# Moving small VectorE steps of an attention kernel to ScalarE and GpSimd, and reordering its last projection

### Which function is being tuned?

```python
q = (x @ Wq).reshape(h, n, d); k = (x @ Wk).reshape(h, n, d); v = (x @ Wv).reshape(h, n, d)
a = jnp.einsum('hnd,hmd->hnm', q, k) * scale
a = a + adj + adj
a = jnp.where(adj == 0.0, -1000000.0, a)
a = jax.nn.softmax(a, axis=-1)
a = jnp.where(adj == 0.0, 0.0, a)
out = jnp.einsum('hnm,hmd->hnd', a, v).transpose(1, 0, 2).reshape(n, h * d)
x = layernorm(x + out @ Wout)
```

### What does the change do?

There are three edits. The weights of the third pair (reciprocal of the softmax sum times the mask factor) are made by ScalarE in two activations in place of one VectorE operation. The first Z of a pair waits for the high part of x alone, and for its low part ahead of the matmuls that read it. In the last Y, the product of the second row tile and first head comes first of four; ScalarE scales it into staging and GpSimd adds it to acc, where VectorE did both in one operation.

```diff
@@ -128,7 +128,7 @@
     o_ps, o_hi_ready, o_lo_ready = sem("o_ps"), sem("o_hi_ready"), sem("o_lo_ready")
     sums_joined, denom_ready, rdenom_ready, weight_ready = (
         sem("sums_joined"), sem("denom_ready"), sem("rdenom_ready"), sem("weight_ready"))
-    y_ps, y_added = sem("y_ps"), sem("y_added")
+    y_ps, y_added, y_scaled, second_added = sem("y_ps"), sem("y_added"), sem("y_scaled"), sem("second_added")
     stats_ready, moments_ready, std_ready, rstd_ready, normed = (
         sem("stats_ready"), sem("moments_ready"), sem("std_ready"), sem("rstd_ready"), sem("normed"))
     stored = sem("stored")
@@ -250,7 +250,7 @@
         return ps[:, 2 * s + h, 0:d]
 
     def last_y_no(s, h):
-        return 2 * LAST + 2 * s + h
+        return 2 * LAST + {(1, 0): 0, (0, 0): 1, (0, 1): 2, (1, 1): 3}[s, h]
 
     block = ctx.enter_context(nc.Block())
 
@@ -469,12 +469,14 @@
             p = i // CP
             f = fill("z", i, h)
             claim(f, 0)
-            pe.wait_ge(xn_lo_ready, p + 1)
+            pe.wait_ge(xn_hi_ready, p + 1)
             pe.wait_ge(p_hi_ready, tile_no(i, h) + 1)
             for at, t in enumerate(halves_of(f)):
                 if at:
                     claim(f, 1)
                 for a in range(2):
+                    if a and not at and i % CP == h == 0:
+                        pe.wait_ge(xn_lo_ready, p + 1)
                     for s in range(ST):
                         z_product(i, h, t, a, 0, s, start=a == s == 0, stop=False)
 
@@ -576,22 +578,23 @@
             pe.wait_ge(wo_lo_ready, H)
             pe.wait_ge(evicted, fill("z", ITEMS - 1, 1) + 1)
             pe.wait_ge(o_lo_ready, LAST + 1)
-            for h in range(2):
-                for a, b in ((0, 0), (0, 1), (1, 0)):
-                    last_y_product(0, h, 0, a, b, start=a == b == 0, stop=False)
+            for a, b in ((0, 0), (0, 1), (1, 0)):
+                last_y_product(1, 0, 0, a, b, start=a == b == 0, stop=False)
+            for a, b in ((0, 0), (0, 1), (1, 0)):
+                last_y_product(0, 0, 0, a, b, start=a == b == 0, stop=False)
             for b in range(2):
-                last_y_product(1, 0, 0, 0, b, start=b == 0, stop=False)
+                last_y_product(0, 1, 0, 0, b, start=b == 0, stop=False)
             pe.wait_ge(o_hi_ready, LAST + 2)
-            for h in range(2):
+            for s in (1, 0):
                 for b in range(2):
-                    last_y_product(0, h, 1, 0, b, start=False, stop=False)
-            last_y_product(1, 0, 0, 1, 0, start=False, stop=False)
+                    last_y_product(s, 0, 1, 0, b, start=False, stop=False)
+            last_y_product(0, 1, 0, 1, 0, start=False, stop=False)
             last_y_product(1, 1, 0, 0, 0, start=True, stop=False)
             pe.wait_ge(o_lo_ready, LAST + 2)
-            for h in range(2):
-                last_y_product(0, h, 1, 1, 0, start=False, stop=True).then_inc(y_ps, 1)
+            for s in (1, 0):
+                last_y_product(s, 0, 1, 1, 0, start=False, stop=True).then_inc(y_ps, 1)
             for a, b in ((0, 0), (0, 1), (1, 0)):
-                done = last_y_product(1, 0, 1, a, b, start=False, stop=a == 1)
+                done = last_y_product(0, 1, 1, a, b, start=False, stop=a == 1)
             done.then_inc(y_ps, 1)
             for e, a, b in ((0, 0, 1), (0, 1, 0), (1, 0, 0), (1, 0, 1), (1, 1, 0)):
                 done = last_y_product(1, 1, e, a, b, start=False, stop=e == a == 1)
@@ -892,6 +895,7 @@
         cut_z(i, 0)
         cut_xn(LAST)
         cut_z(i, 1)
+        make_weights(LAST - 1)
         high_p(BY_DVE, 0)
         exps(BY_DVE, 0)
         cut_o(LAST - 1)
@@ -914,6 +918,11 @@
         cut_wo(LAST, 1)
         for t in range(T):
             cut_last_o(t)
+
+        act.wait_ge(y_ps, last_y_no(1, 0) + 1)
+        act.wait_ge(weight_ready, LAST + 1)
+        act.wait_ge(xn_lo_ready, PAIRS)
+        act.activation(staging[:, 0:d], y_last(1, 0), ACT.Copy, scale=weight[:, 0, 1:2]).then_inc(y_scaled, 1)
         for s in range(ST):
             act.wait_ge(moments_ready, s + 1)
             act.activation(std[:, s:s + 1], moments[:, s, 1:2], ACT.Sqrt, bias=eps[:, :]).then_inc(std_ready, 1)
@@ -1044,6 +1053,9 @@
             if i == BY_DVE + 1:
                 cut_wo(LAST, 0)
         cut_wo(LAST, 1)
+        pool.wait_ge(y_scaled, 1)
+        pool.wait_ge(y_added, 2 * ST * LAST)
+        pool.tensor_tensor(acc[:, 1, :], acc[:, 1, :], staging[:, 0:d], ALU.add).then_inc(second_added, 1)
 
     @block.vector
     def _(dve):
@@ -1293,12 +1305,15 @@
         def add_last(s, h):
             dve.wait_ge(y_ps, last_y_no(s, h) + 1)
             dve.wait_ge(weight_ready, LAST + 1)
-            dve.wait_ge(y_added, 2 * ST * LAST + (2 * s + 1 if h else 0))
+            if s:
+                dve.wait_ge(second_added, 1)
+            else:
+                dve.wait_ge(y_added, 2 * ST * LAST + h)
             dve.scalar_tensor_tensor(acc[:, s, :], y_last(s, h), weight[:, h, s:s + 1],
                                      acc[:, s, :], ALU.mult, ALU.add).then_inc(y_added, 1)
 
         def take_stats(s):
-            dve.wait_ge(y_added, 2 * ST * LAST + 2 * s + 2)
+            dve.wait_ge(y_added, 2 * ST * LAST + s + 2)
             dve.bn_stats(stats[:, s, :], acc[:, s, :]).then_inc(stats_ready, 1)
 
         def take_moments(s):
@@ -1317,7 +1332,6 @@
         def normalise():
             add_last(0, 0)
             add_last(0, 1)
-            add_last(1, 0)
             take_stats(0)
             add_last(1, 1)
             take_moments(0)
@@ -1435,7 +1449,6 @@
         reduce_maxes(LAST, 0)
         gather_sums(LAST - 1)
         invert_sums(LAST - 1)
-        make_weights(LAST - 1)
         cut_z(i, 1)
         shift(BY_DVE, 0)
         add_bias(g, 1)
```

### What does the profiler show before the change?

How to read it: one execution, slowest core, us unless ns; L and a number is a source line. 1 busy time by engine, 2 the same in 40 slices (tenths; PEclk the granted TensorE clock), 3 DMA queues, 4 the chain that set the end, 5 groups by cost and what they waited for, 6 DMA issues and landing times.

```text
span 389.9 us, 5752 instructions; the slowest of 8 cores (388.3 to 389.9 us)
## 1 busy us (share of the span) xinstructions
PE 380.7 (98%) x1728; PEld 315.8 (81%) x1728; DVE 276.9 (71%) x363; ACT 164.1 (42%) x192; POOL 185.3 (48%) x113
## 2 busy tenths in 40 slices
PE   7999999999999999999999999999999999999994
PEld 7878888888888888888888888888888887778883
DVE  2889877689687488855747398774728598798664
ACT  4552442363533423653341712835170613577521
POOL 0378852469544516664452704757180702248410
PEclk9999999999999999999999999999999999999998
DMA  7766200010000001020000001021000000001000
GB/s 205 237 205 181 91 0 3 0 54 2 1 0 2 0 2 55 2 81 27 2 0 2 1 0 56 1 83 27 0 2 0 0 2 1 28 1 29 0 0 29
DMA packets 5213, 13.74 MB, mean 35 GB/s; under 512 B 576, under 2 KB 1344, under 8 KB 5184
## 3 DMA queue, kind: packets, MB, share of 16 engines
q1 hardware_dynamic: 4896, 13.11, 11.0%
q10 hardware_dynamic: 288, 0.26, 0.2%
HBM read 13.11 MB, written 0.26 MB: 34 GB/s over the span
## 4 chain that ended last, share of the span: by engine, by line
PE 94%; DVE 2%; DMA 2%; issue 1%; SPq 0%; ACT 0%; DVEq 0%; ACTq 0%
PE ps_ring L465 23%; PE ps_ring L439 22%; PE ps_o L494 21%; PE ps_ring L417 15%; PE ps_ring L429 7%; PE ps_o L558 2%; PE ps_ring L359 2%; DMA logits<-wk_second 2%; PE ps_ring L558 1%; PE ps_o L359 0%; PE ps_ring L398 0%; DVE keymax L1147 0%; DVE z_lo L1215 0%; DVE acc L1297 0%; DVE logits L1131 0%
## 5 line engine op out<-in xcount | busy, mean ns | idle before, releaser
L972 POOL TENSOR_TENSOR logits<-logits,maxes 128x1024 f32<-128x1024 f32 x23 | 54.9, 2410 | 82.4 <-DVE keymax L1147 55.4
L783 ACT ACTIVATE z_hi<-ps_ring 128x1024 fp32r<-128x1024 f32 (+1 forms) x35 | 29.2, 854 | 101.8 <-PE ps_ring L465 101.8
L1115 DVE TENSOR_TENSOR qk_lo<-ps_ring,qk_hi 128x1024 fp32r<-128x1024 f32 (+1 forms) x34 | 34.6, 1031 | 42.5 <-ACT qk_hi L752 42.5
L752 ACT ACTIVATE qk_hi<-ps_ring 128x1024 fp32r<-128x1024 f32 (+1 forms) x34 | 29.0, 870 | 44.5 <-PE ps_ring L429 44.5
L1215 DVE TENSOR_TENSOR z_lo<-ps_ring,z_hi 128x1024 fp32r<-128x1024 f32 (+1 forms) x35 | 34.7, 1008 | 18.1 <-ACT z_hi L783 18.1
L1207 DVE TENSOR_TENSOR p_lo<-logits,p_hi 128x1024 fp32r<-128x1024 f32 x32 | 43.2, 1372 | 4.0 <-ACT logits L773 4.0
L1131 DVE TENSOR_TENSOR logits<-ps_ring,bias 128x1024 f32<-128x1024 f32 (+1 forms) x39 | 39.5, 1028 | 7.0 <-PE ps_ring L439 6.5
L1147 DVE TENSOR_TENSOR keymax<-keymax,logits 128x512 f32<-128x512 f32 x48 | 36.0, 750 | 6.5 <-DVE logits L1131 4.0
L768 ACT ACTIVATE p_hi<-logits 128x1024 fp32r<-128x1024 f32 x32 | 33.8, 1055 | 14.2 <-DVE logits L1202 11.9
L465 PE MATMUL ps_ring<-p_hi,xa_hi 128*128 128x512 f32 x128 | 39.7, 391 | 0.0
L465 PE MATMUL ps_ring<-p_hi,xa_lo 128*128 128x512 f32 x128 | 39.5, 389 | 0.0
(11 more groups left out here) (184 smaller groups left out, 711.8 us busy)
## 6 DMA issues: line engine op xcount, KB each, us to landing
bias<-adj_t SPq DMA_DIRECT2D x4, 512.0 KB, 8.1
wo_raw<-wout SPq DMA_DIRECT2D x8, 256.0 KB, 4.6
logits<-wv SPq DMA_DIRECT2D x4, 512.0 KB, 4.6
staging<-x_n SPq DMA_DIRECT2D x4, 512.0 KB, 5.0
logits<-wk_t SPq DMA_DIRECT2D x3, 512.0 KB, 10.0
staging<-x_t SPq DMA_DIRECT2D x3, 512.0 KB, 4.2
staging<-x_first SPq DMA_DIRECT2D x2, 256.0 KB, 6.7
wo_raw<-wq_t ACTq DMA_DIRECT2D x2, 128.0 KB, 3.3
```

The lines of the kernel that those rows point to most:

```text
L972: pool.tensor_tensor(tile, tile, maxes[:, h, :].unsqueeze(1).to_broadcast([P, WIDE // R, R]), ALU.subtract).then_inc(shifted, 1)
L1115: done = dve.tensor_tensor(lo, ps[:, banks, :].rearrange("p t (h r) -> p t h r", h=2), hi, ALU.subtract)
```

### How long did it take before?

| what | value |
|---|---|
| median of 3 runs | 412.5 us (391.79 to 439.71) |
| the profiled execution: time | 391.71 us |
| the profiled execution: span of the slowest core | 389.9 us |
| spans of the 8 cores | 388.3 to 389.9 us |
| TensorE busy | 380.7 us, 98% of the span |
| VectorE busy | 276.9 us, 71% |
| GpSimd busy | 185.3 us, 48% |
| ScalarE busy | 164.1 us, 42% |
| chain that ended last | TensorE 94%, VectorE 2%, DMA 2%, issue 1% |

### What was predicted before the run?

TensorE, busy for 98% of the span, was taken as the bound. The weights' 1.0 us and the tail's 0.4 us, 1.4 us off the profiled 391.71, gave 390.3 us, with a range of 389.2 to 392.6.

### What happened to the run time?

The kernel needs nearly the same time, 0.46% less.

The changed kernel took 390.17 us, the median of 23 runs, beside 392.24 us for the kernel before, also the median of 23 runs. The ratio is 0.9954, with a 95% interval of 0.9933 to 0.9975: between 1.0 and 2.6 us faster, 1.8 us in the middle. Nine runs before (411.9 to 439.7 us) and four after (409.9 to 410.8 us) were in a slower state that comes with either kernel; the medians hold them, and the ratio leaves them out.

What follows compares the result with a forecast made beforehand.

Steps and rivals of the forecast that it cites:

- The weights: Third pair, VectorE: GpSimd's cut of x holds the 4-element product about 1.4 us (1.59 against 0.16), and the next cut of Z.
- an operation of VectorE with one operand in PSUM isn't held: VectorE's cut of Z behind the third pair's weights: if GpSimd doesn't hold it, both TensorE waits go, 1.0 us.
- Its size: Third pair's weights: TensorE's waits of 0.2 us for the cut and 0.8 for the key maxima go, 1.0 us, no more.
- Z's split wait: First Z of a pair: gives nothing; x's last low part is done at 327.5, that Z starts at 333.8.
- TensorE's list of waits has none for x: Z's wait for x: TensorE's list shows no such wait, so splitting it gives nothing.
- The tail: Behind the last matmul: one of three VectorE adds of 0.56 us leaves, the first product comes 0.1 us later, 0.4 us remain.
- The slower end of the range: Strongest way to a slower end: GpSimd holds the cut of Z and the tail's detour is late, 392.2 us.
- a hold on the cut of Z: Third pair, slower case: GpSimd holds VectorE's cut of Z just as it held the weights; with the late detour, 392.2 us.
- a late detour over ScalarE and GpSimd: Tail, slower case: two handovers deliver half a microsecond after VectorE needs it; with the hold on Z's cut, 392.2 us.

### Why was the prediction right, and where it was not?

The prediction gave 390.3 us, 1.4 us faster, and the kernel took 390.17 us, 1.8 us faster by the ratio (1.0 to 2.6). The kernel became faster mainly because VectorE no longer makes the third pair's weights while GpSimd cuts x: that gave 1.4 us, and the split wait of Z 0.4 us; the new tail gave nothing. So the time was right by a sum of which one term was right in kind and short in size, one was missing, and one was not there. That the errors, +0.4, +0.4 and -0.4 us, cancelled in part, and that the forecast came within 0.2 us of the median, is luck.

**The weights: right, and the main cause.** The prediction took the 1.59 us of a product of 4 elements a partition on VectorE, beside 0.16 us for the same operation elsewhere, for time in which GpSimd's cut of x held it. This is shown: moved to ScalarE alone, the kernel's ratio to the kernel before was 0.994 (0.9917 to 0.9964), and left on VectorE but moved to where GpSimd is idle, the product took 0.15 us and the ratio was 0.9948 (0.9923 to 0.9974). Both moved TensorE's matmuls 1.4 us forward at this place. A larger operation shows the same sign: in the second pair the cut of the probabilities, whose operands both lie in SBUF, began while GpSimd cut x and took 2.16 us, where half of its kind take 1.22 or less. It ended 1.08 us behind GpSimd, as if it had waited for it; no run moved it.

```profile
162.43 2.40 POOL L932 TENSOR_TENSOR xa_lo<-staging,xa_hi 128x1024 fp32r<-128x1024 f32 x1
...
163.75 2.16 DVE L1207 TENSOR_TENSOR p_lo<-logits,p_hi 128x1024 fp32r<-128x1024 f32 x1
```

That an operation of VectorE with one operand in PSUM isn't held was right as well: the cut of Z took 1.22 us within the 2.41 us of GpSimd's cut of x. The Trainium skill (GPSIMD Engine Reference, section "Key points") says that GpSimd shares its SBUF interfaces with VectorE and contends with VectorE instructions that have two SBUF inputs, or run in a two-port mode. The traces agree on the first: the product has two SBUF inputs; no run here bears on the mode.

**Its size: 1.0 us was said, "no more", and 1.4 came.** The term was read from TensorE's list of waits, 0.2 and 0.8 us. But the list counts idle time behind the shown end of a matmul, and a matmul is shown for 0.39 us while they follow each other every 0.23 us. Each stop so costs some 0.16 us more than the list says: the matmul behind the 0.2 us wait started 0.37 us late against the steady pace (328.79 us where 328.42 was due, two matmuls behind 327.96).

```profile
327.96 0.61 PE L494 MATMUL ps_o<-z_hi,wv_lo 128*128 128x512 f32 x2
...
328.79 1.16 PE L494 MATMUL ps_o<-z_lo,wv_hi 128*128 128x512 f32 x4 [0.21 <-DVE z_lo L1215]
```

In the same way the 0.76 us wait for the key maxima cost 0.92 us, and the matmuls just behind the two stops lost another 0.1 us of pace, which makes up the 1.4.

**Z's split wait: said to give nothing, gave 0.4 us.** The step that failed is "TensorE's list of waits has none for x". The prediction looked at the last pair alone, where x is ready 6 us ahead, and at a list in which this wait doesn't stand. In the second and third pair GpSimd's cut of x ended 0.2 us ahead of the first weight load of Z; the idle time stood in the waits of the weight loads under "issue", 0.6 us in three, of which two, 0.15 and 0.16 us, are these. With this edit alone TensorE gained 0.21 and 0.23 us at the first Z of these pairs; the times alone (ratio 0.9987, 0.9963 to 1.001) could not have shown it.

**The tail: said to give 0.4 us, gave 0.0.** The step that failed is that with one of three adds of 0.56 us gone from VectorE the end comes 0.4 us earlier. The durations of ScalarE (0.48 us) and GpSimd (0.72) were well estimated; the order of the end was not. From the last matmul's end to the end of the last scaling VectorE needs 3.56 us before and 3.55 after. Two things ate the gain. First, an add taken from the row is worth less than its 0.56 us: with the weights alone moved, which also moves the place where VectorE's queue stands still, the old tail takes 3.36 us, and the new one, with 14 waits that are already met put into VectorE's queue ahead of it, 3.28. So the edit by itself is worth some 0.1 us: the statistics now follow directly on the add whose sum they read, 0.59 us behind its start, where an independent add stood between and they followed that by 0.40, and the first product of VectorE comes one matmul (0.12 us) later. Second, a standstill of 0.40 us in VectorE's queue fell between two waits of the last add and cost 0.27 us there; in the old tail it cost 0.20. It is not GpSimd: with the 14 entries it was gone, while GpSimd's add ended at the same 0.54 us behind the last matmul. What makes the queue stand still is open.

**The slower end of the range** was argued from a hold on the cut of Z and from a late detour over ScalarE and GpSimd. The first did not occur, and the detour's add ended 0.54 us behind the last matmul, before VectorE could use it at 0.81 (the start of the last add without the standstill).

### What carries over to other kernels?

A VectorE operation of a few elements that takes many times its usual time is worth a look at what GpSimd runs beside it; moving it a few lines may do as well as another engine. Where TensorE is the bound, look for its stops by laying the starts of equal matmuls side by side, and read the rows of its weight loads under "issue" too, for the list of waits leaves stops out and shows the others too small. A tail of short dependent operations doesn't shrink by the time of the operation taken out: write down which one feeds which, and compare the ends of several kernels against the last matmul before a step of 0.2 us there is believed.

### What did the runs show of the hardware that was not expected?

VectorE's queue stands still for about 0.40 us at a fixed number of its instruction stream. Counted in the traces of core 0 from the first recorded entry of VectorE, the entry that comes late in the tail is number 828 in the kernel before (0.40 us behind the end of the entry ahead, where 0.04 to 0.05 is usual), after the change (0.40), with Z's wait split alone (0.40), with the weights moved later (0.42) and with the tail alone (0.40), though it is a wait for the weights in some, a wait for GpSimd's add in another and the statistics in a third. With the weights alone 827 and 828 start 0.22 and 0.23 us behind the start of the entry ahead, and with 14 entries more, number 828 falls into a wait in which VectorE is idle for 1.80 us and costs nothing.

Number 444, 384 entries ahead of it, comes 0.40 us late on every core of all seven kernels. It is the same cut in all of them, so it shows a second place and not that the number alone matters. Number 60, another 384 ahead, mostly comes some 0.2 us late. Number 188 comes 0.40 to 0.42 us behind its wait, but the operation ahead of it runs for nearly all of that time; 316, 572 and 700 lie in or beside waits or other operations. So a distance of 384 is what shows, and a shorter one of 128 would fit but isn't shown.

What causes it was not tried. The Trainium skill (Runtime: NRT & Kernel Launch, section "Instruction fetch mechanics") says that an engine's instructions are refilled in blocks of 256 while it runs, at a cost that is mostly hidden. The traces show another distance and a cost that isn't hidden in a tail, and no run here shows that fetching is the reason.
